# Routing steps placed in the attention slots of a two-layer transformer kernel: earlier release of one PSUM bank, four slots less lag, rank counts in two products, and a separate sequence for the last batches

**Profiler page.** One profiled execution on the slowest core, in us unless ns is written; L12 is line 12 of the kernel. 1 busy time (PEld: TensorE's weight loads), 2 busy tenths in 40 slices (PEclk: granted clock), 3 DMA queues, 4 the chain that ended last, 5 costly groups with the idle time before them and its releaser, 6 DMA issues. The chain is left out here.

```text
span 2476.1 us, 33278 instructions
## 1 busy us (share of the span) xinstructions
PE 2012.7 (81%) x10054; PEld 1176.8 (48%) x10054; DVE 1729.4 (70%) x2438; ACT 1211.1 (49%) x2475; POOL 1440.6 (58%) x1145
## 2 busy tenths in 40 slices
PE   2699988988886299992788888898988897649998
PEld 1334444443334289991334443444443443237776
DVE  4587776665633455552399999999999999945554
ACT  1176654555552343331666666676666665312232
POOL 7344433433223244441399999989998999824444
PEclk9599998898876599995899999999999998869999
DMA  4555444342211554442303040304031221011100
GB/s 87 107 108 98 88 90 87 86 89 74 60 32 60 163 110 77 75 63 55 146 0 137 18 137 17 137 23 148 31 124 58 88 85 61 1 61 35 34 26 26
DMA packets 230947, 185.87 MB, mean 75 GB/s; under 512 B 148457, under 2 KB 201329, under 8 KB 230786
## 3 DMA queue, kind: packets, MB, share of 16 engines
q1 hardware_dynamic: 217490, 166.11, 24.3%
q0 software_dynamic: 13296, 17.77, 4.0%
HBM read 134.33 MB, written 49.49 MB: 74 GB/s over the span
## 5 line engine op out<-in xcount | busy, mean ns | idle before, releaser
L1503 POOL TENSOR_TENSOR mb_dbu<-mb_dtu,mb_bbc 128x1024 f32<-128x1024 f32 x256 | 601.2, 2359 | 72.7 <-DVE mb_hp L1645 48.0
L374 ACT ACTIVATE at_probs<-at_t_ps 128x512 f32<-128x512 f32 x512 | 295.2, 595 | 277.3 <-PE at_t_ps L649 263.7
L466 DVE TENSOR_REDUCE at_mx<-at_s_ps 128x2 f32<-128x1024 f32 x256 | 311.5, 1222 | 159.3 <-PE at_s_ps L658 151.4
L1708 PE MATMUL mb_y_ps<-mb_hc,mb_ident 128*128 128x512 f32 x640 | 329.2, 640 | 75.4 <-DVE mb_hc L1653 75.4
L1647 DVE TENSOR_TENSOR_SCAN mb_da_ps<-mb_da_ps,mb_dbu 128x1024 f32<-128x1024 f32 x160 | 365.2, 2283 | 17.2 <-ACT mb_da_ps L1556 17.2
L649 PE MATMUL at_t_ps<-at_qst,at_kst 64*128 64x512 f32 x512 | 217.7, 522 | 47.1 <-ACT at_probs L374 42.3
L1708 PEld LDWEIGHTS mb_y_ps<-mb_hc,mb_ident 128*128 128x128 f32 x640 | 123.2, 202 | 243.3 <-issue 123.9
L1509 POOL TENSOR_TENSOR mb_hp<-mb_hp,mb_cbc 128x1024 f32<-128x1024 f32 x96 | 226.5, 2360 | 0.0
L934 POOL DMA_INDIRECT x<-m_o,m_xs x71 | 111.3, 1568 | 191.9 <-DMA x<-m_o,m_xs 100.6
L1645 DVE TENSOR_TENSOR_SCAN mb_hp<-mb_da_ps,mb_dbu 128x1024 f32<-128x1024 f32 x96 | 218.8, 2279 | 0.0
L1653 DVE TENSOR_TENSOR mb_hc<-mb_da_ps,mb_cbc 128x1024 f32<-128x1024 f32 x160 | 196.0, 1225 | 19.4 <-PE mb_y_ps L1708 1.5
(11 more groups left out here) (286 smaller groups left out, 4359.7 us busy)
## 6 DMA issues: line engine op xcount, KB each, us to landing
mb_bbc<-mb_scr SPq DMA_DIRECT2D x64, 512.0 KB, 6.2
mb_cbc<-mb_scr SPq DMA_DIRECT2D x64, 512.0 KB, 6.5
at_qst<-at_scr SPq DMA_DIRECT2D x192, 64.0 KB
at_kst<-at_scr SPq DMA_DIRECT2D x192, 64.0 KB
m_xs<-rt_rows SPq DMA_DIRECT2D x71, 129.0 KB
at_scr<-at_qk_hi SPq DMA_DIRECT2D x32, 256.0 KB
at_scr<-at_qk_lo SPq DMA_DIRECT2D x32, 256.0 KB
m_raw<-in_m_w SPq DMA_DIRECT2D x16, 352.0 KB, 3.4
```

Of the source, the lines that this page charges most:

```text
L374: act.activation(probs[:, c, h, :], t_ps[:, k % 2, :], ACT.Exp, scale=SCALE).then_inc(exp_done, 1)
L466: dve.tensor_reduce(out, s_ps[:, m % 2, :, :], AX.X, ALU.max).then_inc(max_done, 1)
L1503: pool.tensor_tensor(dbu[:, q % 3, :, :], dtu_2, bbc[:, 2 * p:2 * p + 2, :], ALU.mult).then_inc(S["dbu_ready"], 1)
L1708: last = pe.matmul(y_ps[:, v % 2, :], ident[:, :], src[:, j, :], start=(q == tile_first[v] and j == 0), stop=(q == tile_last[v] and j == 1))
```

**Old kernel.**

| what | value |
|---|---|
| time, median of 3 runs | 2469.56 us (2466.34 to 2475.23) |
| the profiled execution's own time | 2477.91 us |
| its span, first to last instruction | 2476.1 us |
| mean granted TensorE clock | 0.882 of full speed |
| TensorE matmul busy | 2012.7 us (81%) |
| VectorE busy | 1729.4 us (70%) |
| GpSimd busy | 1440.6 us (58%) |
| ScalarE busy | 1211.1 us (49%) |

**Computes.**

```python
x = x + attention(layernorm(x))          # 16 heads of 16, softmax over 512 keys, output projection, bias
x = x + moe_swiglu(layernorm(x))         # 8 experts, 2 per token
x = x + mamba_block(layernorm(x))
x = x + moe_linear(layernorm(x))

def moe_swiglu(x):
    probs = softmax(x @ router_weight)   # [4096, 8]
    _, topk_idx = top_k(probs, 2)
    local_probs = probs * one_hot(topk_idx, 8).sum(1)
    y1, y2 = split(einsum('th,ehf->tef', x, w1), 2)
    o = einsum('tef,efh->teh', silu(y1) * y2, w2)
    return einsum('teh,te->th', o, local_probs)
```

**Modification.**

- The main loop of slots now ends at slot `NT` (32), one slot beyond the last tile, where before it ended at slot `NT + 14`.
- `leave_bank`, VectorE's emptying of the small bank, stood behind `max_pair(ahead, 1)`. Its parts are now `take_rows` and `differences`, ahead of `max_pair(ahead, 1)`. TensorE fills the bank at step 2 of the slot, as before.
- The second half of the row transposes moves from step 2 of the lag-12 slot to step 13 of the lag-11 slot, and its copy behind `max_pair(ahead, 6)`. Logits go from lag 13 to 12, choice and ranks from 14 to 13, places from 15 to 14, the scatters from lags 15 to 18 to lags 14 and 15 (four each).
- The ranks were one product over all rows and four more over later rows. Now VectorE makes running sums over the four row groups with one scan, and TensorE needs two products.
- What is left of batches 5, 6 and 7 is written out behind the loop on each engine. There the output projections, the transposes, logits and ranks use the banks that attention no longer needs, in place of `f_ps` alone.

```diff
-        both = sb("both", [P, 5, E0])
+        both, before = sb("both", [P, E0, 5]), sb("before", [P, E0, 5])
+        keep = sb("keep", [P, E0, 5])
...
-        SLOTS = range(-15, NT + 15)
+        SLOTS = range(-15, NT + 1)
...
+                store(NB - 2)
+                store(NB - 1)
...
+                    for c in range(2):
+                        if (n := batch(t, 14 + c)) is not None:
+                            scatter(n, c)
+                add_bias(NB - 1)
+                for n in range(NB - 3, NB):
+                    for c in range(2):
+                        scatter(n, c)
...
+                        if k == 7 and (n := batch(t, 12)) is not None:
+                            exp_logits(n)
+                        if k in (6, 10) and (n := batch(t, 13)) is not None:
+                            copy_rows(n, 2 * (k == 10))
+                n = NB - 2
+                copy_rows(n - 1, 0)
+                copy_rows(n - 1, 2)
+                log_var(n)
+                inverse_root(n)
+                for a in range(4):
+                    normalise(n, a)
+                exp_logits(n)
+                log_var(n + 1)
+                inverse_root(n + 1)
+                copy_rows(n, 0)
+                for a in range(4):
+                    normalise(n + 1, a)
+                copy_rows(n, 2)
+                exp_logits(n + 1)
+                copy_rows(n + 1, 0)
+                copy_rows(n + 1, 2)
...
-                        dve.tensor_tensor(both[:, 0:4, :], masks[:, 0], masks[:, 1], ALU.add).then_inc(R["r_both"], 1)
-                def leave_bank(t):
-                    for h in range(2):
-                        if (n := batch(t, 11 + h)) is not None:
-                            dve.wait_ge(R["r_T_ps"], 2 * n + h + 1)
-                            wait(dve, R["r_logits"], n)
-                            dve.tensor_copy(rT[:, :, 2 * P * h:2 * P * h + 2 * P], f_ps[:, :].rearrange("p (k c) -> p k c", k=2)).then_inc(R["r_T"], 1)
-                    if (n := batch(t, 13)) is not None:
-                        z_in = f_ps[:, 0:4 * E0].rearrange("p (k e) -> p k e", k=4)
-                        dve.wait_ge(R["r_logits"], n + 1)
-                        steps(dve.tensor_reduce(zmax[:, :], z_in, AX.X, ALU.max))
-                        dve.tensor_tensor(pr[:, :, :], z_in, per_row(zmax[:, :]), ALU.subtract).then_inc(R["r_z"], 1)
-                def rank_rows(n):
+                        in_order = both[:, :, 0:4].rearrange("p e k -> p k e")
+                        steps(dve.tensor_tensor(in_order, masks[:, 0], masks[:, 1], ALU.add))
+                        flat = lambda ap: ap.rearrange("p e k -> p (e k)")
+                        dve.tensor_tensor_scan(flat(before[:, :, :]), flat(keep[:, :, :]), flat(both[:, :, :]), 0.0, ALU.mult, ALU.add).then_inc(R["r_both"], 1)
...
                 for t in SLOTS:
                     ahead = tile(t + 2)
                     if (p := tile(t - 6)) is not None:
-                        n, a = p // 4, p % 4
-                        dve.wait_ge(xo_biased, n + 1)
-                        dve.wait_ge(wo_ready, p + 1)
-                        dve.tensor_tensor(xo[:, n % 2, a, :], f_ps[:, 0:D], xo[:, n % 2, a, :], ALU.add).then_inc(xo_ready, 1)
+                        add_tile(p, f_ps)
                     max_pair(ahead, 0)
                     if t == 0:
                         dve.wait_ge(R["r_const"], 16 * N_RCONST)
                     if (n := batch(t, 10)) is not None:
                         newton(n)
-                    if (n := batch(t, 14)) is not None:
+                    if (n := batch(t, 13)) is not None:
                         choose(n, 0)
...
+                    if (n := batch(t, 11)) is not None:
+                        take_rows(n, 0, f_ps)
+                    if (n := batch(t, 12)) is not None:
+                        differences(n, f_ps)
                     max_pair(ahead, 1)
-                    leave_bank(t)
                     if (p := tile(t - 6)) is not None:
-                        n, a = p // 4, p % 4
-                        dve.wait_ge(xo_ready, p + 1)
-                        wait(dve, R["r_var"], n)
-                        dve.bn_stats(rstats[:, a, :], xo[:, n % 2, a, :]).then_inc(R["r_stats"], 1)
+                        tile_stats(p)
...
                     max_pair(ahead, 2)
                     if (n := batch(t, 9)) is not None:
-                        dve.wait_ge(R["r_stats"], 4 * n + 4)
-                        wait(dve, R["r_norm_set"], n)
-                        for a in range(4):
-                            last = dve.bn_aggr(rmv[:, a, :], rstats[:, a, :])
-                        last.then_inc(R["r_var"], 1)
+                        variances(n)
+                    if (n := batch(t, 13)) is not None:
+                        choose(n, 1)
                     if (n := batch(t, 14)) is not None:
-                        choose(n, 1)
-                    if (n := batch(t, 15)) is not None:
                         places(n)
...
                     max_pair(ahead, 6)
-                    if (n := batch(t, 14)) is not None:
-                        rank_rows(n)
+                    if (n := batch(t, 11)) is not None:
+                        take_rows(n, 1, f_ps)
                     if (n := batch(t, 13)) is not None:
-                        dve.wait_ge(R["r_exp"], n + 1)
-                        steps(dve.tensor_reduce(total[:, :], pr[:, :, :], AX.X, ALU.add))
-                        steps(dve.reciprocal(scale[:, :], total[:, :]))
-                        steps(dve.tensor_tensor(pr[:, :, :], pr[:, :, :], per_row(scale[:, :]), ALU.mult))
+                        rank_rows(n, f_ps)
+                    if (n := batch(t, 12)) is not None:
+                        shares(n)
                     max_pair(ahead, 7)
+
+                n = NB - 2
+                choose(n - 1, 0)
+                choose(n - 1, 1)
+                add_tile(4 * n + 3, f_ps)
+                tile_stats(4 * n + 3)
+                variances(n)
+                rank_rows(n - 1, t_ps[:, 0, :])
+                places(n - 1)
+                newton(n)
+                for a in range(4):
+                    add_tile(4 * n + 4 + a, s_ps[:, a // 2, a % 2, :])
+                    tile_stats(4 * n + 4 + a)
+                    if a == 1:
+                        take_rows(n, 0, t_ps[:, 1, :])
+                        take_rows(n, 1, o_ps[:, :])
+                variances(n + 1)
+                differences(n, f_ps)
+                newton(n + 1)
+                shares(n)
+                choose(n, 0)
+                choose(n, 1)
+                take_rows(n + 1, 0, s_ps[:, 0, 0, :])
+                take_rows(n + 1, 1, s_ps[:, 0, 1, :])
+                rank_rows(n, t_ps[:, 0, :])
+                places(n)
+                differences(n + 1, s_ps[:, 1, 0, :])
+                shares(n + 1)
+                choose(n + 1, 0)
+                choose(n + 1, 1)
+                rank_rows(n + 1, s_ps[:, 1, 1, :])
+                places(n + 1)
...
-                def ranks(n):
+                def ranks(n, bank):
 
                     pe.wait_ge(R["r_both"], n + 1)
-                    pe.matmul(f_ps[:, 0:5 * E0], tri[:, 0, :], both[:, :, :].rearrange("p k e -> p (k e)"), start=True, stop=False)
-                    for a in range(4):
-                        later = f_ps[:, (a + 1) * E0:5 * E0].rearrange("p (k e) -> p k e", e=E0)
-                        last = pe.matmul(later, tri[:, 1, :], both[:, a, :].unsqueeze(1).broadcast_to([P, 4 - a, E0]), start=False, stop=(a == 3))
-                    last.then_inc(R["r_ranks"], 1)
+                    pe.matmul(bank[:, 0:5 * E0], tri[:, 0, :], both[:, :, :].rearrange("p e k -> p k e"), start=True, stop=False)
+                    pe.matmul(bank[:, E0:5 * E0], tri[:, 1, :], before[:, :, 0:4].rearrange("p e k -> p k e"), start=False, stop=True).then_inc(R["r_ranks"], 1)
...
-                        if k == 13 and (n := batch(t, 14)) is not None:
+                        if k == 13 and (n := batch(t, 11)) is not None:
                             for free in f_free:
                                 pe.wait_ge(*free)
-                            ranks(n)
+                            rows_T(n, 1, f_ps)
+                            f_free = ((R["r_T"], 2 * n + 2),)
+                        if k == 13 and (n := batch(t, 13)) is not None:
+                            for free in f_free:
+                                pe.wait_ge(*free)
+                            ranks(n, f_ps)
                             f_free = ((R["r_run"], n + 1),)
-                        if k == 2:
-                            stays = [(batch(t, lag), lag) for lag in (11, 12, 13) if batch(t, lag) is not None]
-                            for n, lag in stays:
-                                for free in f_free:
-                                    pe.wait_ge(*free)
-                                if n == 0 and lag == 11:
```

(156 more changed lines are left out.)

20 lines of the change are left out of this document (5 added, 15 removed).

**Forecast.** TensorE was taken to set the pace in the attention slots. From 2469.6 us, 20 came off there and 14 behind the last tile, giving 2435.6; predicted 2436 us, range 2418 to 2456.

**Effect.** New time over old: 0.9746, so faster.

The changed kernel takes 2409.88 us (median, 2405.28 to 2414.89) beside 2472.39 us for the kernel before in the same series: ratio 0.9746, 95% interval 0.9711 to 0.9782, so 62.5 us less. The profiled execution spans 2409.4 us at a mean granted clock of 0.898 (2476.1 us at 0.882 before).

A forecast was written before the change was run, and what follows sets the result against it.

The forecast's parts named there:

- Idle time at the bank: Attention slots: TensorE's waits for VectorE to empty the small bank, 16 visits, about 29 us, nearly all expected to go.
- a visit near the end of the slot stalls nothing: Attention slots: late visits not seen to stall TensorE; output projection behind the ranks, already there, shows 0.0 us idle.
- Not all of it comes back, 20 us in all: Attention slots: only part of the removed idle time becomes time saved; 20 us counted, three fewer rank products per batch included.
- The discount for waits on the exponentials: Attention slots: waits for ScalarE's exponentials, already 26.6 us, would take some of the idle time saved.
- The granted clock as the way to a slower kernel: Denser or differently spaced TensorE loses 0.05 of clock over some 700 us: about 40 us cost, time about 2477; slower 0.03.
- Rank products: Attention slots: three rank products fewer in each batch, included in the 20 us without a size of their own.
- Behind the loop: Behind the last tile: new sequence overlaps output projections with batch 6 routing, less lag for batch 5; 14 us saved.
- tables and last scatters follow as before: Behind the last ranks: table steps and last scatters were expected to follow unchanged.
- The later phases, forecast to stay: Phases after the tables and last scatters: expected to stay, with no term in the sum.

**Why the prediction was wrong in size.**

The measured time is 2409.9 us, 62.5 us less than the kernel before; forecast were 34 us less (2436 us, range 2418 to 2456). The direction was right, the loop of slots was mis-sized (20 us forecast, 59.7 measured), and the sequence behind it was sized well.

**The main cause.** Of the 66.7 us that the span lost, 59.7 lie in the attention loop, all in its slots 11 to 31, where the routing runs. The larger part comes from the small PSUM bank. VectorE emptied it behind a maxima reduction, so TensorE stood still 1.6 to 1.9 us in each of three visits per batch, and behind 13 of these 15 stops it ran at the lower of its two clocks for some microseconds. With the emptying put earlier and nothing else changed the kernel took 2436.0 us in place of 2471.3 (ratio 0.9866, 0.9827 to 0.9905). The loop got 41.6 us shorter: in slots 11 to 31 it lost 22.3 us of idle time of TensorE and 19.4 us of busy time, with the same products. The other part comes from the scatters, the DMAs by which GpSimd sends the rows to the lists by expert. For each batch two of them were issued in each of four slots, and in slots 24 and 28 VectorE (1.6 us) and ScalarE (3.2 us) stood still beside them; TensorE waited 2.5 us for ScalarE and went on at the lower clock. On top of early emptying and ranks in two products, four scatters in each of two slots took another 20.5 us off the loop (579.8 to 559.3 us, the kernel 2418.1 us); the whole change has 563.3.

**Idle time at the bank: right.** The forecast was that nearly all of some 29 us goes. Ahead of the transposed maxima it went from 27.3 to 0.7 us, and all idle time of TensorE in slots 11 to 31 fell from 60.0 to 31.6 us. That a visit near the end of the slot stalls nothing held as well: the output projection behind it shows 0.0 us idle.

**"Not all of it comes back, 20 us in all": wrong, the step that failed.** The loop gave 59.7 us, three times that. The discount for waits on the exponentials was not due (that wait was 24.7 us in slots 11 to 29 before and is 21.3 now). Missing from the sum was the clock. The profile before showed it: a wait of 1.91 us, then a score product of 0.79 us in place of 0.50, and a granted clock of 0.84 over slots 11 to 31, where the ten slots without routing have 1.00. In the changed kernel it is 0.92, and busy time is 31.2 us shorter, of which the rank products left out are about 3 us (five batches of 1.04 us for eight small matmuls, now 0.40 us for two). The Trainium skill ("TensorE: Matmul & The Clock Gate", section "What's actually happening") says of the clock that the throttled state is the default and activity releases it. The trace agrees in part: the same products are at 1.2 GHz behind 13 of the 15 waits and at 2.4 GHz in the ten slots without routing, but behind two of the waits they kept 2.4 GHz.

**The granted clock as the way to a slower kernel: wrong sign.** The prediction saw the clock only as a risk that might cost 40 us. It was a gain, as waits and stops that bring it down were taken away.

**The scatters: not in the sum at all.** The prediction has no term for their regrouping. It took 20.5 us off the loop when tried on top of early emptying and two rank products, 15.4 of them in the three slots that had a stop. Moving the second half of the row transposes to step 13, tried the same way, took 3.5 us, which the intervals do not part from nothing.

**Rank products.** Counted as a small part of the 20 us. Alone in the kernel before they gave 9 us (2462.1 us, ratio 0.9955, 0.9936 to 0.9974), as slow stretches behind the eight small matmuls went. The parts do not add: early emptying alone took 41.6 us off the loop and two rank products alone 11.9, but both together 43.2. And with the early emptying taken out of the changed kernel (for the first half of the rows and the logits) the loop got only 8.7 us longer, since 7.6 us of busy time went as 16.1 us of idle time came.

**Behind the loop: right.** Forecast 14 us, measured 13.2 (57.2 to 44.0 us from the last copy of the attention output to the first step of the tables that the expert phase reads). Most of it is the new sequence: the five kernels tried with the old one took 53.7 to 56.1 us there, the one other kernel with the new one 44.0. The sentence that tables and last scatters follow as before missed 2.5 us: GpSimd was still issuing the scatters of batch 6 when the last places were ready, and the first expert product comes 30.5 us behind the first table step in place of 28.0. The later phases, forecast to stay, gave 2.6 us.

**What stays open.** What makes the stops at the scatters isn't known. By the records of TensorE its products ended some 2 us before VectorE and ScalarE went on. The ends of TensorE in a profile are estimates (the Trainium skill, "Perfetto Trace Analysis", section "Summary: the profiler window per engine type"), so they may have ended later; no run here shows it. Nor is it known what decides where a stop comes. In the traces of all eight kernels a first scatter 0.90 to 0.91 us behind the start of the 64 small matmuls of the value projection came with a stop (ten of ten), and one 1.16 to 1.33 us behind it, with these matmuls at full clock, came with none (nine of nine). The regrouping moved that start too, so the number of scatters in a slot and the moment of the first are not told apart. The shorter lag of the routing was not tried by itself either.

**What to carry to other kernels.**

Where TensorE sets the pace, price a short wait twice: its own length, and the products behind it at the slower clock; here removing 22 us of idle time took 19 us of slow products away too. Read the granted clock slot by slot before summing, and look at the slots that the change leaves alone for the clock they reach. Single prices of such waits don't add up, so try the parts together, and count the place of another engine's small DMA issues in a slot as part of the change.

**What the runs showed of the hardware.**

- A wait of TensorE of 1.6 to 1.9 us between dense products was followed by products at half clock in 13 of 15 cases of the kernel before (value products 1.93 us for eight in place of 1.07), some 3.3 us long where nothing else slowed the slot (worked out from 20.7 us at a granted 0.92 in slot 11). Behind two waits of 1.91 us there was no such stretch, and five of the 13 waits stood behind logits products, which the third point here is about.
- Eight small rank matmuls behind a wait of 0.80 us were followed by some 10 us at half clock (output projection 3.78 us in place of 1.99, slot 14 at a granted 0.79); two in their place behind a wait of 0.78 us were not. With the waits at the bank gone the same eight behind a wait of 0.79 us were not either (slot 14 at 1.00).
- Sixteen logits matmuls of 8 columns (1.95 us) were followed by a slow stretch with no wait ahead of them, in the changed kernel: slot 12 takes 19.89 us at a granted 0.83, which is some 6.8 us at half clock.
- A first scatter of GpSimd 0.90 to 0.91 us behind the start of 64 small matmuls went with a stop of VectorE (1.6 to 2.35 us) and ScalarE (3.2 us) in ten of ten cases. A stop of VectorE also came once behind the loop of the changed kernel, 2.1 us, between the logits product and its first reader.
